# Attention of an audio tower: weighing by halves in every second step, other TensorE work in the steps between, group sums copied out before they are scaled

**Profile.** The page is one execution under the profiler, slowest core; times in us unless marked ns, Lnnn a source line. Parts: engine busy times, 40 slices in busy tenths (PEclk is TensorE's granted clock), DMA queues, the critical chain, the costliest instruction groups (busy, mean ns, idle before and its releaser), DMA issues. The chain is left out here.

```text
span 1945.3 us, 57261 instructions
## 1 busy us (share of the span) xinstructions
PE 1421.3 (73%) x17960; PEld 970.8 (50%) x17960; DVE 1006.1 (52%) x4272; ACT 934.5 (48%) x2423; POOL 422.0 (22%) x575
## 2 busy tenths in 40 slices
PE   8655399999999634765656899998777751799990
PEld 4334133433334323542325777776555540699990
DVE  1388222222222326666986899997466661233333
ACT  1144388888888421445332444444322210577870
POOL 0032100000000100004541111112035355255551
PEclk9765699999999756987765555555665655799995
DMA  3012433223331070112343333322001012967747
GB/s 75 4 48 95 101 49 49 41 32 46 47 47 24 18 283 7 32 32 92 161 192 97 86 86 86 80 75 66 3 18 32 24 31 55 282 204 209 210 137 196
DMA packets 152215, 167.83 MB, mean 86 GB/s; under 512 B 47855, under 2 KB 128957, under 8 KB 150206
## 3 DMA queue, kind: packets, MB, share of 16 engines
q1 hardware_dynamic: 132390, 133.98, 26.0%
q0 software_dynamic: 13504, 26.54, 4.2%
q10 hardware_dynamic: 6232, 6.14, 1.2%
HBM read 101.67 MB, written 66.53 MB: 86 GB/s over the span
## 5 line engine op out<-in xcount | busy, mean ns | idle before, releaser
L668 ACT ACTIVATE att_e<-tower_banks,att_guard 125x750 f32<-125x750 f32 x384 | 339.5, 886 | 76.3 <-PE tower_banks L565 72.1
L565 PE MATMUL tower_banks<-att_piece_b,att_piece_a 96*125 96x375 bf16 x768 | 203.4, 352 | 25.9 <-DMA att_piece_b<-head_pieces 9.7
L590 PE MATMUL tower_banks<-att_e,att_values 125*32 125x187 f32 (+2 forms) x2816 | 198.9, 356 | 14.8 <-DVEq L733 14.6
L2140 POOL DMA_INDIRECT result_rows<-experts_y,experts_index x128 | 128.1, 1001 | 133.1 <-DVE experts_y L2263 110.7
L1677 POOL DMA_INDIRECT slot_rows<-finish_rows,finish_slot_in x96 | 115.3, 1201 | 166.4 <-ACT finish_rows L1891 107.9
L565 PEld LDWEIGHTS tower_banks<-att_piece_b,att_piece_a 96*125 96x125 bf16 x768 | 82.2, 139 | 130.3 <-ACT att_e L668 99.1
L729 DVE COPY att_values<-attention_values_n 125x64 f32 (+1 forms) x96 | 18.8, 195 | 244.5 <-ACT att_e L668 227.2
L1223 POOL TENSOR_TENSOR coef_products<-delta_values_k_all 128x675 f32 (+8 forms) x72 | 76.4, 1076 | 250.4 <-PEq L1231 187.1
L1455 PE MATMUL tower_banks<-delta_kv,delta_state 32*32 32x10 f32 x4800 | 112.1, 204 | 23.3 <-ACT delta_state L1501 9.3
L2218 ACT ACTIVATE experts_inner<-tower_banks,routing_b 128x240 f32<-128x240 f32 x256 | 105.8, 462 | 46.2 <-PE tower_banks L2173 46.0
L2173 PE MATMUL tower_banks<-experts_xT,experts_w_chunks 128*128 128x240 f32 x512 | 117.8, 374 | 13.4 <-issue 12.6
(11 more groups left out here) (259 smaller groups left out, 2710.6 us busy)
## 6 DMA issues: line engine op xcount, KB each, us to landing
routing_w<-moe_w SPq DMA_DIRECT2D x128, 256.0 KB
chunk_coefficients<-coef_out SPq DMA_DIRECT2D x8, 2812.5 KB, 8.3
delta_coef<-chunk_coefficients SPq DMA_DIRECT2D x25, 900.0 KB, 5.2
delta_k_rows<-key_rows SPq DMA_DIRECT2D x600, 5.0 KB
head_pieces<-heads_pieces SPq DMA_DIRECT2D x8, 1125.0 KB, 5.3
att_piece_a<-head_pieces SPq DMA_DIRECT2D x96, 93.8 KB
att_piece_b<-head_pieces SPq DMA_DIRECT2D x96, 93.8 KB
slot_rows<-expert_of_batch_zeros POOLq DMA_DIRECT2D x6, 1290.0 KB, 12.2
```

The costliest lines, as they stand in the source:

```text
L565: mm = nc.tensor.matmul(psum[2 * (q % 2) + half][0:TT, 0:HALF], piece_a[:, g, q, j * TT:(j + 1) * TT], piece_b[:, g, q, half * HALF:(half ...
L590: mm = nc.tensor.matmul(psum[4 + half][32 * q:32 * q + 32, lo:hi], values[0:TT, s % EBUFS, q, :, :].rearrange("p a f -> p (a f)"), e[0:TT, ...
L668: nc.scalar.activation(e[0:TT, s % EBUFS, q, :].rearrange("p (a t) -> p a t", a=2), psum_banks[0:TT, 2 * (q % 2):2 * (q % 2) + 2, 0:HALF], ...
L2140: nc.gpsimd.indirect_dma_start(pairs_dram, bass.IndirectOffsetOnAxis(index[0:HP, u, k:k + 1], 0), y[0:HP, u, k, :], None, bounds_check=B * ...
```

**Starting point.**

| | us |
|---|---|
| median of 3 runs (1948.89 to 1956.69) | 1949.94 |
| profiled execution | 1947.17 |
| its span | 1945.3 |
| PE busy / PE weight loads / VectorE / ScalarE, whole span | 1421.3 / 970.8 / 1006.1 / 934.5 |
| attention: first exponential starts, last one starts | 225.2, 654.4 |
| ScalarE idle before the exponentials, in all | 76.3 |
| TensorE's granted clock, 350 to 500 us | 1.00 of full |

**Computes.**

```python
def _L0_attn_ref(x, delta_w, qkv_w, g1, g2, g3):
    B, T, C = x.shape          # 8, 750, 128
    H = 8; D = C // H          # D = 16
    W = qkv_w + delta_w
    w = (x @ W.T).reshape(B, T, H, D).transpose(0, 2, 1, 3)
    att = jnp.einsum('bhif,bhjf->bhij', _rmsnorm(w, g1), _rmsnorm(w, g2)) / sqrt_d
    score = jax.nn.softmax(att, axis=-1) + jax.nn.softmax(att, axis=-2)
    y = jnp.einsum('bhij,bhjf->bihf', score, _rmsnorm(w, g3))
    return y.reshape(B, T, C) @ W
h = h + _L0_attn_ref(_layernorm(h, axis=-1), ...)
```

**Modification.** TensorE weighs a half of a set (375 columns) in every even step, 8 steps behind the scores in place of 6. Turns of scales (12 a batch) and projections (12 matmuls in 10 places) stand in the odd steps. VectorE copies a group's sums to SBUF (`raw`) as soon as each half's weighing has ended, which frees the banks, and multiplies them later by the turned scales straight from PSUM (`scaled`); the copy of the scales to SBUF is gone. At the start, the loads of the first pieces are issued ahead of the other loads and without a wait, and the exponential's first use, which brings its table, no longer waits for set-up. The reload of pieces waits on the count of scores directly.

```diff
         scales = m.sbuf("scales", [128, G, NT, 4, 2, F])
         first_exp = m.sbuf("first_exp", [1, 1])
-        scaleT = m.sbuf("scaleT", [128, L])
         ys = m.sbuf("ys", [128, G, L])
-        loaded, setup = m.sem("loaded"), m.sem("setup")
-        guard_psum = m.sem("guard_psum")
+        loaded, start_loaded = m.sem("loaded"), m.sem("start_loaded")
+        picked_out, guard_psum, guard_ready = m.sem("picked_out"), m.sem("guard_psum"), m.sem("guard_ready")
         ab_ready = [m.sem(f"ab_ready{g}") for g in range(G)]
-        ab_free = [m.sem(f"ab_free{g}") for g in range(G)]
         att_ready, att_free, e_free = (m.sem(s) for s in ("att_ready", "att_free", "e_free"))
         values_ready, scales_ready, scaleT_psum = (
             m.sem(s) for s in ("values_ready", "scales_ready", "scaleT_psum"))
-        y_psum, y_free, ys_ready, out_psum, out_free = (
-            m.sem(s) for s in ("y_psum", "y_free", "ys_ready", "out_psum", "out_free"))
+        y_free, ys_ready, out_psum, out_free = (
+            m.sem(s) for s in ("y_free", "ys_ready", "out_psum", "out_free"))
         dve_chain, dve_done = m.sem("dve_chain"), m.sem("dve_done")
         gate = m.sem("gate")
         SETS = G * NT
         assert SETS % EBUFS == 0
-        LAG = 6
-        CUTS = [(0, 0, 188), (0, 188, HALF), (1, 0, 188), (1, 188, HALF)]
+        LAG = 8
+        STEPS = 4 * SETS
+        TURNS_0, TURNS_1, PROJECTIONS = range(31, 43, 2), range(45, 57, 2), range(9, 29, 2)
         def batches(eng, body):
...
                 body(b, False)
+        def pieces(sp, b, g):
+            for dst, which in ((piece_a, [0, 0, 1, 1, 0, 2]), (piece_b, [3, 4, 3, 4, 5, 3])):
+                for k, piece in enumerate(which):
+                    src = pieces_dram[bass.ds(b, 1), piece, g * 64:(g + 1) * 64, :]
+                    sp.dma_start(dst[k * F:(k + 1) * F, g, :, :],
+                                 src.rearrange("o (q f) t -> f (o q) t", f=F)).then_inc(ab_ready[g], 16)
         with nc.Block() as block:
             @block.sync
             def _(sp):
+                sp.dma_start(head_start[:], io["head_start"]).then_inc(start_loaded, 16)
+                pieces(sp, 0, 0)
                 sp.dma_start(w2[:], io["w_qkv_rows"]).then_inc(loaded, 16)
                 sp.dma_start(w2d[:], io["w_delta_rows"]).then_inc(loaded, 16)
-                sp.dma_start(head_start[:], io["head_start"]).then_inc(loaded, 16)
-                with sp.Fori(0, B) as b:
+                pieces(sp, 0, 1)
+                with sp.Fori(1, B) as b:
                     for g in range(G):
-                        sp.wait_ge(ab_free[g], b + 1)
-                        for dst, which in ((piece_a, [0, 0, 1, 1, 0, 2]), (piece_b, [3, 4, 3, 4, 5, 3])):
-                            for k, piece in enumerate(which):
-                                src = pieces_dram[bass.ds(b, 1), piece, g * 64:(g + 1) * 64, :]
-                                sp.dma_start(dst[k * F:(k + 1) * F, g, :, :],
-                                             src.rearrange("o (q f) t -> f (o q) t", f=F)).then_inc(ab_ready[g], 16)
+                        sp.wait_ge(att_ready, STEPS * (b - 1) + 4 * NT * (g + 1))
+                        pieces(sp, b, g)
             @block.tensor
             def _(pe):
-                pe.wait_ge(setup, 1)
+                pe.wait_ge(picked_out, 1)
                 nc.tensor.matmul(psum[6][:, 0:B * H], ones[:], dsel[:].rearrange("p b h -> p (b h)"),
                                  start=True, stop=True).then_inc(guard_psum, 1)
-                pe.sem_inc(ab_free[0], 1)
-                pe.sem_inc(ab_free[1], 1)
-                pe.wait_ge(setup, 2)
+                pe.wait_ge(guard_ready, 1)
                 def scores(b, s, q):
...
                                               piece_b[:, g, q, half * HALF:(half + 1) * HALF], start=True, stop=True)
                     mm.then_inc(att_ready, 1)
-                    if j == NT - 1 and q == 3:
-                        pe.wait_ge(att_ready, 4 * SETS * b + (4 * s + q + 1))
-                        pe.sem_inc(ab_free[g], 1)
-                def weigh(b, s, k):
+                def weigh(b, s, half):
                     j = s % NT
-                    half, lo, hi = CUTS[k]
+                    if half == 0:
+                        pe.wait_ge(values_ready, SETS * b + (s + 1))
                     if j == 0:
-                        if k % 2 == 1:
-                            lo = hi
-                        else:
-                            hi = HALF
-                    if k == 0:
-                        pe.wait_ge(values_ready, SETS * b + (s + 1))
-                    if k % 2 == 0 and j == 0:
                         pe.wait_ge(y_free, 2 * G * b + (2 * (s // NT) + half + 1))
-                    for q in range(4 if hi > lo else 0):
-                        mm = nc.tensor.matmul(psum[4 + half][32 * q:32 * q + 32, lo:hi],
+                    for q in range(4):
+                        mm = nc.tensor.matmul(psum[4 + half][32 * q:32 * q + 32, 0:HALF],
                                               values[0:TT, s % EBUFS, q, :, :].rearrange("p a f -> p (a f)"),
-                                              e[0:TT, s % EBUFS, q, half * HALF + lo:half * HALF + hi],
+                                              e[0:TT, s % EBUFS, q, half * HALF:(half + 1) * HALF],
                                               start=(j == 0), stop=(j == NT - 1), skip_group_check=True)
-                    if k % 2 == (1 if j > 0 else 0):
-                        mm.then_inc(e_free, 1)
-                    if k % 2 == 1 and j == NT - 1:
-                        pe.wait_ge(e_free, 2 * (SETS * b + s + EBUFS) + half + 1)
-                        pe.sem_inc(y_psum, 1)
+                    mm.then_inc(e_free, 1)
                 def turn_scales(b, g, t):
...
                     t, g = divmod(n, G)
                     if n == 0:
-                        pe.wait_ge(ys_ready, 2 * G * b + 2 * G)
+                        pe.wait_ge(ys_ready, G * b + G)
                         pe.wait_ge(out_free, (G + 1) * b + (G + 1))
                     mm = nc.tensor.matmul(psum[6 + t // 3][0:TT, (t % 3) * D:(t % 3 + 1) * D],
...
-                    for s in range(SETS):
-                        for q in range(4):
-                            scores(b, s, q)
-                            at = 4 * s + q + 1
-                            if 4 * NT <= at < 4 * NT + NT:
-                                turn_scales(b, 0, at - 4 * NT)
-                            if at == 4 * SETS:
-                                turn_scales(b, 1, 0)
-                            if at < NT and not first:
-                                turn_scales(b - 1, 1, at)
-                            n = 4 * s + q - LAG
-                            if n >= 0:
-                                weigh(b, n // 4, n % 4)
-                            elif not first:
-                                weigh(b - 1, SETS + n // 4, n % 4)
-                            at = 4 * s + q - LAG - 4
-                            if 0 <= at < G * NT and not first:
-                                project(b - 1, at)
+                    for n in range(STEPS):
+                        scores(b, n // 4, n % 4)
+                        if n % 2 == 0 and n >= LAG:
+                            weigh(b, (n - LAG) // 4, (n - LAG) % 4 // 2)
+                        elif n % 2 == 0 and not first:
+                            weigh(b - 1, (n - LAG + STEPS) // 4, (n - LAG) % 4 // 2)
+                        if n in TURNS_0:
+                            turn_scales(b, 0, TURNS_0.index(n))
+                        if n in TURNS_1:
+                            turn_scales(b, 1, TURNS_1.index(n))
+                        if n + STEPS in TURNS_1 and not first:
+                            turn_scales(b - 1, 1, TURNS_1.index(n + STEPS))
+                        if n in PROJECTIONS and not first:
+                            at = PROJECTIONS.index(n)
+                            for k in ((0, 1), (2, 3))[at] if at < 2 else (at + 2,):
+                                project(b - 1, k)
                 batches(pe, body)
-                for n in range(4 * SETS - LAG, 4 * SETS):
-                    weigh(B - 1, n // 4, n % 4)
-                for t in range(1, NT):
-                    turn_scales(B - 1, 1, t)
+                for n in range(STEPS, STEPS + LAG):
+                    if n % 2 == 0:
+                        weigh(B - 1, (n - LAG) // 4, (n - LAG) % 4 // 2)
+                    if n in TURNS_1:
+                        turn_scales(B - 1, 1, TURNS_1.index(n))
                 for n in range(G * NT):
                     project(B - 1, n)
...
             @block.scalar
             def _(act):
-                act.wait_ge(setup, 2)
                 act.sem_inc(att_free, 2)
                 act.sem_inc(e_free, 2 * EBUFS)
-                act.wait_ge(loaded, 48)
```

(56 more changed lines are left out.)

**Forecast.** Attention's loop of exponentials, scores and weighing was taken to set the pace, with nothing changed after it: 1949.9 - 35 (steps) - 5 (start) + 0.7 (tail) = about 1910. Predicted 1909 us, 1886 to 1929 in 8 cases of 10.

**After the run.** Run time went down by 3.1%.

The changed kernel takes 1889.44 us (median of 4, 1882.69 to 1894.90) against 1949.41 (median of 4, 1944.48 to 1956.69): ratio 0.9688, interval 0.964 to 0.9735, faster by about 3%.

A forecast was written before the change was run, and what follows sets the result against it.

The forecast's parts named there:

- Waits at the group ends: In attention, copying sums out before scales are turned lets the next group's weighing start without waiting, removing stalls of about 2.24 us.
- The stall of 2.24 us: Wait before the exponential at 284.56 us, read as a group-end loss, with a like stall assumed at the other group end.
- a step's 1.12 us: Attention's time per step before, against 0.925 in plain steps; the rest lost to extra TensorE work and at group ends.
- Halves and the free odd steps: Turns and projections move to attention steps without weighing, where extra work lies under the even scores' wait; even steps weigh longer.
- a loop through the exponential: Plain attention steps before: exponential ends, 0.28 us to scores, 0.68 to next but one exponential, 0.89 long; 1.85 for two steps.
- The size of the chain: Four attention steps after: 0.28 + 0.46 scores + about 0.88 half + 0.68 odd scores + 1.81 exponentials, 4.1 us, 1.03 a step.
- the estimate of 395 us: Attention's 384 steps after the change, about 395 us in place of 430: 35 saved.
- The start: Attention's first exponential waits 8.62 us, mostly for pieces loaded behind the set-up; issuing those loads first gives back about 5.
- The tail: End of attention: one more half to weigh, about 0.7 us lost.
- Nothing after attention changes: Stages behind attention stay as they were, so the whole sum saved reaches the kernel's end.
- The other side: Attention with 1.0 us halves and projections not fitting odd steps: 1.14 a step, 438 us, kernel near 1953; slower given 0.02.

**Why the prediction was right, and what it left out.**

The forecast was 1909 us with a range of 1886 to 1929; 1889.4 came, inside, nearer its fast end, with 60 us gained where 40 were summed.

**The main cause.** Attention works through 384 steps, 48 in each of eight batches; in each, ScalarE takes one exponential of scores that TensorE has made, and TensorE also weighs finished exponentials, before in quarters of a set (187 or 188 columns) in every step, after in halves (375 columns) in every even step. These exponentials were held back by TensorE's instruction stream, and the change removed three holds of about the same size. A settled batch is one at full clock, not the first or last; each row adds one thing to the row above, and what a thing is worth was measured in this order only:

| kernel | settled batch, us | step | median, us |
|---|---|---|---|
| before | 53.55 | | 1949.4 |
| sums copied out at once | 51.49 | -2.06 | 1934.65 |
| and TensorE without waits for the end of its own matmuls | 49.24 | -2.25 | 1906.83 |
| and turns and projections in alternate steps, weighing 8 steps behind the scores, VectorE's work in the new places, loads of pieces first (still quarters) | 48.71 | -0.53 | 1908.89 |
| and halves in even steps (the whole change) | 46.20 | -2.51 | 1889.4 |

7.35 us a batch is 59 us over eight. Attention fell by 56.9: the first batch gained nothing (49.4 to 49.8), and three later ones gained 8.6 to 10.0 (below).

**Waits at the group ends (right).** I said that copying the sums out before the scales are turned would end the stalls at the group ends, twice a batch. With that alone the gaps between exponentials there fell from 2.22 and 2.30 us to 1.23. The stall of 2.24 us that I had read was not a usual one: it fell into a stretch of half clock, and in a settled batch ScalarE waited 1.24 and 1.32 us there.

**TensorE's waits for itself (missed).** I put all the rest of a step's 1.12 us down to turns, projections and group ends. Yet the kernel before made TensorE wait, three times in each group, for its own last matmuls in order to raise a flag for another engine; the diff takes these waits out, and I did not name them. A kernel without them and otherwise as with the copy out took 2.25 us less a batch (49.24), more than the copy out itself. My sum was not short by this, because it gave every step the length of a plain one of the new kernel, whatever had held it before; that this was allowed was luck.

**Halves and the free odd steps (right in mechanism).** With quarters a plain step is full: TensorE goes from 0.46 us of scores to 0.45 of weighing and back, 0.91 of the 0.92 period, so every projection adds its 0.27 us and a turn 0.11. I had read that period as a loop through the exponential, with 0.28 us from the exponential's end to the scores that take its banks. But in those 0.28 us, from 650.64 to 650.92, TensorE was still weighing, without idle time between its rows:

```profile
650.01 0.54 PE L565 MATMUL tower_banks<-att_piece_b,att_piece_a 96*125 96x375 bf16 x2
650.47 0.52 PE L590 MATMUL tower_banks<-att_e,att_values 125*32 125x187 f32 x8
650.92 0.54 PE L565 MATMUL tower_banks<-att_piece_b,att_piece_a 96*125 96x375 bf16 x2
```

With halves it is a loop, and the odd steps have room: the steps with a projection or a turn take what the others take, but for one place a batch, behind the first of the two steps that hold two projections, with gaps of 1.03 and 1.23 us in place of 0.88 and 0.93. With the extra work moved into the even steps, four steps took 4.07 us in place of 3.80, one projection more, though TensorE's sum of work was the same. The plain steps themselves grew, from 0.92 to 0.95, as forecast in direction.

**The size of the chain (mis-sized).** I had 4.1 us for the four steps and so 1.03 a step; it was 3.80 and 0.95. The half holds TensorE 0.77 us and not 0.88, a figure for which I had given no working; the 0.99 us that I had read for it was a mean over stretches at half and at full clock. And the even scores start 0.14 us after the exponential that frees their banks, not 0.28, since TensorE is free by then. A settled step, wider odd ones included, averaged 46.20 / 48 = 0.96 us: 0.07 less than I had, in 384 steps some 26 us, of which the first batch, in part at the lower clock, took back about 4. So the estimate of 395 us for all steps came out at 372. That the half's columns set the chain was shown by a kernel that leaves out half of the weighing, 188 columns in place of 375: steps fell to 0.86 to 0.88 us and the kernel to 1861.06.

**The start (right in the trace, not seen in the total).** The first exponential came 11.7 us after attention's first load in place of 16.8, the 5 forecast. With the old start put back alone the kernel took 1889.39 us against 1889.44, so no run shows the 5 us of my sum in the kernel's time. In the two traces 2.1 us of it are left at the next stage's first tile; the first batch was 1.2 us shorter with the old start, with a granted clock of 0.86 in place of 0.83.

**The tail and what follows (wrong in small).** I had 0.7 us of loss for one more half at the end; the stretch behind the last exponential was 2.5 us shorter. With the copy out alone it was shorter too, 17.0 us against 21.1 before and 18.6 after, so the new places of the turns are not needed for it. The final projections began 7.4 us behind the last exponential's start before, 5.9 with the copy out alone and 5.8 after, and took 5.5, 2.9 and 4.6 us, the 2.9 at full clock. "Nothing after attention changes" held for the work. The later stages took 13.7 us longer in the profiled execution, but that is scatter: in the six traces of the experiments, with the same code there, they took 1263.8 to 1274.4 us, against 1269.8 before and 1283.5 after.

**The other side (did not come).** A step of 1.14 us, with halves of 1.0 us and projections that do not fit, was the way to no gain. The half held 0.77 us, and single projections fit; the widest gap, 1.23 us, came once a batch, behind a step with two.

**What to carry to other kernels.**

Look for waits that an engine makes for its own work only to pass a flag on: let the other engine count the first one's own signals instead. Where two buffers alternate between engines, write the loop from "buffer freed" to "buffer freed" and sort the work into what stands in it and what stands beside it; work put beside it costs nothing until the engine's sum is full, and a coarser piece in the loop can pay even though it lengthens the plain steps. Copy accumulated sums out of PSUM before anything that they must wait for, if the next accumulation needs the banks.

**What was not expected of the hardware.**

The granted clock cost more than some parts of the change. In the profiled execution of the kernel with the copy out alone TensorE kept busy and yet stayed at half its clock (1.2 of 2.4 GHz) for the first 49 us of the first batch. Windows of that kernel, then of the one that also leaves out TensorE's waits for its own matmuls; the columns are the length, the busy time (and count) of PE, PEld, DVE, ACT and POOL, the granted clock, and the share and GB/s of the DMA engines:

```profile
231.00:236.00 5.00, 5.00 (x28) 1.88 (x24) 0.70 (x4) 2.75 (x7) 0.00 (x0) 0.50 0.00 0
236.00:241.00 5.00, 5.00 (x38) 1.47 (x30) 0.70 (x4) 3.36 (x9) 0.00 (x0) 0.50 0.00 0
...
260.00:270.00 10.00, 9.64 (x60) 3.57 (x63) 2.08 (x7) 4.88 (x10) 0.00 (x0) 0.50 0.60 74
```

```profile
231.00:236.00 5.00, 5.00 (x24) 1.71 (x24) 0.70 (x4) 2.82 (x6) 0.00 (x0) 0.50 0.00 0
236.00:241.00 5.00, 5.00 (x52) 1.77 (x50) 0.70 (x4) 4.71 (x11) 0.00 (x0) 0.89 0.00 0
```

Steps at half clock took 1.60 us where plain ones take 0.92, and the batch 64.9 us in place of 48.1. What kept the clock down stays open. The ten executions of the kernel with the copy out alone spread from 1921.7 to 1947.2 us. The Trainium skill ("TensorE: Matmul & The Clock Gate", What's actually happening) has two levels of the clock, half and full, and calls the start at the lower one variable from run to run, under 1% of a typical kernel; the runs agree in kind, and 64.9 - 48.1 = 16.8 us of 1940 is 0.9%.

The kernel before also fell back to the lower clock after some of its stalls: its granted clock was 0.97 in the windows 250 to 300, 300 to 350, 500 to 550 and 550 to 600 us, and the batches around them took 56.1, 54.8 and 54.9 us against 53.55; a fifth dip, with 0.50 from 637.5 to 640 us, lies in the last batch. The first dip begins with the weighing that follows a wait of TensorE of 0.93 us for VectorE at a group's end. The kernel after has 1.00 from 250 to 550 us, and its batches from the second to the seventh took 46.1 to 46.2 us. In none of the seven traces of kernels with the copy out, the one that has only that among them, does the clock fall again before the last exponential once it has risen to full. Each is a single execution, so that the copy out ended the dips is likely and not proved; it fits the 8.6 to 10.0 us that three batches gained.
